# A column scan with gates: the order of ScalarE's copy of the wrap piece and of its two sigmoids

## What was changed

In each half-step ScalarE's order was: sigmoid of r, sigmoid of z, copy of the other half's upper edge, tanh. It becomes: sigmoid of r, copy of the other half's upper edge, sigmoid of z, tanh. No operation, wait or buffer is added or taken away, and no other engine's program changes.

```diff
-            def gates(h, w):
+            def reset_gate(h, w):
                 act.wait_ge(r_sum[h], w)
                 a(gr[h], psum[:, 4 * h, 0:HB], ACT.Sigmoid).then_inc(r_gate[h], 1)
+
+            def update_gate(h, w):
                 act.wait_ge(z_sum[h], w)
                 a(gz[h], psum[:, 4 * h + 1, 0:HB], ACT.Sigmoid).then_inc(z_gate[h], 1)
...
             def scan_step(w, parity):
-                gates(0, w)
+                reset_gate(0, w)
                 state_edges(1, w - 1, parity)
+                update_gate(0, w)
                 candidate(0, w)
-                gates(1, w)
+                reset_gate(1, w)
                 state_edges(0, w, 1 - parity)
+                update_gate(1, w)
                 candidate(1, w)
```

## The program it belongs to

```python
def _cell(prev_col, cur_col, weight_ih, bias_ih, weight_hh, bias_hh):
    pad = jnp.pad(prev_col, ((0, 0), (1, 1), (0, 0)))
    x = jnp.concatenate([pad[:, :-2], pad[:, 1:-1], pad[:, 2:]], axis=-1)
    i_vals = jnp.einsum('bhk,ok->bho', x, weight_ih) + bias_ih
    h_vals = jnp.einsum('bhc,oc->bho', cur_col, weight_hh) + bias_hh
    r_i, z_i, n_i = jnp.split(i_vals, 3, axis=-1)
    r_h, z_h, n_h = jnp.split(h_vals, 3, axis=-1)
    r = jax.nn.sigmoid(r_i + r_h)
    z = jax.nn.sigmoid(z_i + z_h)
    n = jnp.tanh(n_i + r * n_h)
    return n * z + cur_col * (1.0 - z)

def step(carry, cur_col):
    new_col = _cell(carry, cur_col, weight_ih, bias_ih, weight_hh, bias_hh)
    return (new_col, new_col)
_, cols = jax.lax.scan(step, s[0], s[1:])     # 63 steps, each needs the one before
```

## The kernel as it stood

| what | value |
|---|---|
| time, median of 3 runs | 681.6 us (679.25 to 681.97) |
| time of the profiled execution | 679.07 us |
| its span in the trace | 677.3 us |
| TensorE (PE) matmul busy | 573.1 us, 85% |
| VectorE (DVE) busy | 494.6 us, 73% |
| ScalarE (ACT) busy | 423.1 us, 62% |
| GpSimd (POOL) busy | 269.5 us, 40% |
| first and last start of the copy `state_edges` (L954) | 132.3 and 392.5 us |
| granted TensorE clock from 195 to 457 us | 1.00 |

### Its profile

One profiled execution on the slowest core, in us unless ns is written; L12 is line 12 of the kernel. 1 busy time (PEld: TensorE's weight loads), 2 busy tenths in 40 slices (PEclk: granted clock), 3 DMA queues, 4 the chain that ended last, 5 costly groups with the idle time before them and its releaser, 6 DMA issues.

```text
span 677.3 us, 21750 instructions
## 1 busy us (share of the span) xinstructions
PE 573.1 (85%) x7884; PEld 466.6 (69%) x7884; DVE 494.6 (73%) x1280; ACT 423.1 (62%) x934; POOL 269.5 (40%) x378
## 2 busy tenths in 40 slices
PE   4689889788888888888888899999778776799996
PEld 2223233577777777777777789998657666699996
DVE  6477685466676666666766668789889889957776
ACT  2345668855555555555555587787738998774442
POOL 6454645044444444444444422203385454202200
PEclk9799899899999999999999999999999999899999
DMA  7800000011111111111111130000306655302215
GB/s 245 294 1 0 1 1 4 9 33 34 31 31 31 31 31 35 34 31 31 31 31 31 31 126 1 1 0 1 96 32 196 211 189 188 119 1 125 109 77 187
DMA packets 21281, 45.64 MB, mean 67 GB/s; under 512 B 5104, under 2 KB 15600, under 8 KB 20352
## 3 DMA queue, kind: packets, MB, share of 16 engines
q1 hardware_dynamic: 20160, 44.97, 20.5%
q10 hardware_dynamic: 672, 0.15, 0.1%
q0 software_dynamic: 416, 0.07, 0.1%
HBM read 28.53 MB, written 8.39 MB: 55 GB/s over the span
## 4 chain that ended last, share of the span: by engine, by line
PE 64%; DVE 16%; issue 11%; ACT 6%; POOL 1%; DVEq 1%; ACTq 0%; POOLq 0%
PE psum L641 21%; PE psum L637 12%; PE psum L603 7%; DVE work L323 6%; PE psum L712 5%; PE psum L850 4%; PE psum L866 4%; PE psum L728 3%; DVE small L1170 2%; PE psum L839 2%; ACT work L328 2%; PE psum L696 2%; PE psum L770 2%; DVE spec L347 1%; ACT spec L891 1%
## 5 line engine op out<-in xcount | busy, mean ns | idle before, releaser
L641 PE MATMUL psum<-spec,matrices 128*64 128x128 f32 x2016 | 164.6, 279 | 38.1 <-issue 38.1
L641 PEld LDWEIGHTS psum<-spec,matrices 128*64 128x64 f32 x2016 | 120.5, 138 | 65.1 <-issue 65.1
L637 PE MATMUL psum<-spec,matrices 128*64 128x128 f32 x1512 | 133.9, 275 | 2.6 <-DVE spec L1272 2.5
L494 POOL TENSOR_TENSOR spec<-spec 32x120 f32<-32x120 f32 x126 | 59.9, 475 | 136.9 <-DVE spec L1288 136.9
L603 PE MATMUL psum<-spec,matrices 128*64 128x512 f32 x384 | 91.6, 633 | 14.8 <-ACT spec L891 8.2
L637 PEld LDWEIGHTS psum<-spec,matrices 128*64 128x64 f32 x1512 | 99.3, 138 | 3.0 <-issue 2.7
L770 PE MATMUL psum<-work 128*32 128x128 f32 x2368 | 74.6, 278 | 26.0 <-ACT work L328 24.3
L770 PEld LDWEIGHTS psum<-work 128*32 128x32 f32 x2368 | 64.9, 111 | 35.6 <-issue 31.1
L960 ACT ACTIVATE spec<-psum 128x128 f32<-128x128 f32 x126 | 35.0, 278 | 76.0 <-PE psum L641 76.0
L323 DVE TENSOR_TENSOR work<-spec,psum 32x512 f32<-32x512 f32 x108 | 73.5, 680 | 8.5 <-PE psum L770 5.3
L603 PEld LDWEIGHTS psum<-spec,matrices 128*64 128x64 f32 x384 | 29.1, 145 | 70.2 <-issue 62.5
(11 more groups left out here) (144 smaller groups left out, 925.2 us busy)
## 6 DMA issues: line engine op xcount, KB each, us to landing
work<-w_dram SPq DMA_DIRECT2D x33, 512.0 KB, 3.3
spec<-work SPq DMA_DIRECT2D x124, 64.0 KB, 1.9
image<-x_dram SPq DMA_DIRECT2D x3, 2048.0 KB, 11.6
out_dram<-image SPq DMA_DIRECT2D x3, 2048.0 KB, 6.3
image<-x_dram SPq DMA_DIRECT2D x4, 512.0 KB, 5.9
work<-w_dram SPq DMA_DIRECT2D x1, 2048.0 KB, 7.7
out_dram<-image SPq DMA_DIRECT2D x4, 512.0 KB, 2.9
kept<-const_dram SPq DMA_DIRECT2D x1, 192.0 KB, 5.9
```

Of the source, the lines that this page charges most:

```text
L494: nc.gpsimd.tensor_tensor(lower_edge(h, parity), below(mix[h]), below(keep[h]), ALU.subtract).then_inc(lower_ready[h], 1)
L637: mm(psum[o, 4 * h + g, 0:HB], sv[:, g, o], state[h], start=True, stop=False)
L641: last = mm(psum[o, 4 * h + g, 0:HB], sv[:, 3 + g, o], e, start=starts, stop=True)
```

## Measured

The kernel now needs 6.9% less time.

The changed kernel takes 634.03 us (median of 4 runs, 633.2 to 634.29); the kernel before took 681.25 us in the same comparison (median of 4, 679.25 to 681.97). The ratio is 0.9309, with a 95% interval of 0.9287 to 0.9331: 47.2 us faster. The profiled execution took 634.22 us, with a span of 632.4 us.

What follows compares the result with a forecast made beforehand. The prediction took TensorE's own work to bound the changed scan at 1.75 us a half-step: 681.6 - 37.8 = 643.8, plus 0.7 us for bubbles, gave 644.5 us, range 641 to 654.

Steps and rivals of the forecast that it cites:

- The ring z sum, z sigmoid, copy, edge matmuls: In the old scan, TensorE and ScalarE waiting on each other set the 2.05 us period; moving the copy cuts this.
- The copy fits into the idle time ahead of the z sigmoid: On ScalarE, the copy runs from about 303.65 to 303.95 in 0.60 us of idle time, before the z sum at 304.01.
- the way to a slower end: State later than z sum, copy delays z sigmoid: 0.1 us more per half-step gives 694 us; chance of slower 0.01.
- The tanh, earlier, lets the state keep up: On ScalarE, the tanh can start up to 0.3 us earlier, so the state is earlier and keeps up with the shorter period.
- TensorE's own work bounds: the half-step falls from 2.05 to 1.75: In the scan, losing TensorE's 0.30 us gap before the edge matmuls leaves its own work as the limit, 1.75 us.
- Both fit, VectorE narrowly: Per half-step, VectorE's five operations take about 1.6 us with gaps and ScalarE's four 1.17 us, within the new period.
- 0.7 us for bubbles left over: Allowance of 0.7 us added to the forecast time for bubbles remaining after the change.
- The sum: Over the scan's 126 half-steps, 0.30 us saved in each gives 37.8 us, nearly all on the path.

## Review

### Why the prediction was right in direction and too small

The kernel became 47.2 us faster (681.25 to 634.03 us, ratio 0.9309, interval 0.9287 to 0.9331); predicted were 644.5 us, and the range of 641 to 654 does not hold the time.

**The main cause.** Before, ScalarE's small copy of the state's wrap piece stood behind the other half's z sigmoid, which waits for TensorE's z sum, and TensorE's next edge matmuls waited for the copy. The ring z sum, z sigmoid, copy, edge matmuls set a half-step of 2.05 us. The change takes the sigmoid and the wait for the z sum out of it, and the half-step falls to 1.62 us (1.97 at every sixth); between the first and the last copy the scan is 47.6 us shorter (260.2 to 212.6), and the gap ahead of the edge matmuls falls from 38.1 to 1.5 us. Two kernels show this from both sides. With the old kernel's copy placed behind the tanh, 0.32 us later than before, the half-step grew to 2.38 us and the kernel to 723.1 us. With the new order, but the copy made to wait for the z sum, it took 650.05 us, 30.8 less than the kernel before in the same comparison: about two thirds of the gain are the sigmoid's place in the ring, and the remaining 16 us at most are the wait for the z sum (the added wait cost some 3 us itself, by an estimate from its trace).

**The copy fits into the idle time ahead of the z sigmoid: right at the old period, with no room at the new one.** It was to run from 0.07 us after the state to 0.06 before the z sum. It starts 0.04 us after the state's end. But at the shorter period the state comes later against the z sum, and the copy holds the z sigmoid back: in one half-step of the trace the sigmoid starts at 291.21, the z sum was done at 291.04. The prediction had named this as the way to a slower end. It acts, within a half-step that is 0.43 us shorter.

**The tanh, earlier, lets the state keep up: right.** In the old kernel its place cost nothing: with the tanh moved ahead of the copy, and the copy behind it, the time rose by 42.3 us. In the changed kernel it stands on the ring: `mix`, VectorE's operation on the tanh's result, starts 0.03 us after its end. No run moved the tanh alone.

**"TensorE's own work bounds: the half-step falls from 2.05 to 1.75": this step failed.** The saving was taken as TensorE's recorded idle time, 0.30 us in a half-step. But a matmul is recorded with 0.27 us from start to end, while the next starts 0.055 us after it, so the last one before a wait is recorded as busy for 0.27 - 0.055 = 0.22 us in which the engine could already take the next. The recorded gap of 0.30 us ahead of the edge matmuls was thus about 0.5 us without issue. The trace before said so in two rows:

```profile
303.81 0.64 PE L637 MATMUL psum<-spec,matrices 128*64 128x128 f32 x8
...
304.71 0.66 PEld L641 LDWEIGHTS psum<-spec,matrices 128*64 128x64 f32 x12 [0.51 <-issue]
```

The eight records of the state matmuls start at 303.81. The prediction has them start at 304.01, which is the recorded end of the matmuls before them. By starts they are through at 303.81 + 8 x 0.055 = 304.25, 0.49 us before the edge matmuls at 304.74. And the weight loads, which do not have that tail, stood idle for 0.51 us. TensorE's real work is 28 x 0.055 = 1.54 us in a half-step, not 1.75. A half-step near the start of the changed scan in which it waited for nothing took 1.54 us (137.88 to 139.42); and with one more matmul in each half-step, two records or 0.11 us, TensorE had no pause left at 1.65 us. So it is not TensorE that bounds the changed scan past its first half-steps. What does is a ring across two other engines, copy, z sigmoid, tanh, `mix`, state, 1.62 us; the prediction had summed each engine alone. With the copy shortened from 0.299 to 0.211 us the half-step fell to 1.58 or 1.59 us.

The Trainium skill bears on this in two places. Perfetto Trace Analysis, section Tensor Engine Instruction (MATMUL, LD_WEIGHTS), states that the profiler estimates a matmul's end from its size and does not observe it. TensorE: Matmul & The Clock Gate, section Step-by-step: what each phase is for, states that the drain of one matmul overlaps the next one's fill, with 55.6 ns from start to start for 128 columns. The trace agrees with the second: 0.055 us from start to start. That the recorded end, 0.27 us after the start, is an estimate, no run here can show.

**"Both fit, VectorE narrowly": right for VectorE and ScalarE taken alone. "0.7 us for bubbles left over": missed.** VectorE's operations with their waits, put at about 1.6 us, are the next limit: with the shorter copy it was VectorE's own order and the tanh that set 1.58 to 1.59 us. But VectorE's 20 loop turns, hidden before, now cost 0.35 us each, 7.0 us, which the 0.7 did not cover. With the loop written out for 9 steps an iteration the kernel took 630.15 us and the pauses fell from 20 to 7.

**The sum, mended.** 106 half-steps lose 0.43 us, the 20 with a loop turn lose 0.08: 45.6 + 1.6 = 47.2 us, where 126 x 0.30 = 37.8 had been put. The loop turns took back part of what the short gap left out, so the two misses partly cancel: by an estimate, the same ring without the turns would have given 126 x 0.43 = 54 us.

### What to carry to other kernels

An engine that runs in order makes every instruction wait for the waits of those ahead of it: a short copy that another engine needs belongs ahead of an instruction that waits for a later event, if its own input is there by then. To size such a gain on TensorE, count its work by the starts of its matmuls, or take the idle time of its weight loads; the idle time between recorded matmul ends leaves out the tail of the last one. Then walk the next ring through all engines at the new period, and look for pauses (loop turns) that the old wait had hidden. Of two candidates for a link, take the one whose end the next start follows at the same distance every time.

### What the runs showed of the hardware

A turn of VectorE's loop left a pause of 0.30 us between two of its operations, 20 times 0.30 both before and after, and cost 0.35 us once nothing hid it. The Trainium skill, Advanced Engine Details and Errata, section Control Flow Timing, gives about 108 ns for a compare-and-branch and 51 ns for a branch; the pause here is longer than both together. Around one turn the chain of waits has two records of VectorE's queue, 0.06 us each, with 0.26 us between them in which nothing is recorded; no run here shows what fills these.

A matmul of 64 columns cost TensorE as much as one of 128: each is two records, and with the added one all 30 records of a half-step follow one another at 0.055 us, each with a weight load of its own.

A ScalarE copy of 32x120 took 0.299 us and one of 32x15 took 0.211 us: an eighth of the elements still takes 71% of the time, so most of so small a copy is not its data.
